# Reading the second weight flag inside the down projection, reordering VectorE's work for two batches, and storing batch 2 from VectorE

### What is the reference?

```python
ek = exp(min(k, 30)); ekv = ek * k              # v is k
nf, df = scan(a = a*decay + ekv), scan(b = b*decay + ek)     # forward in time
nb, db = the same scans, reverse in time
euk = exp(min(u + k, 30))
num = nf + nb - ekv + euk * k
den = df + db - ek + euk
y = sigmoid(x) * num / max(den, 1e-8) * (0.8 + 0.2 * tf)
g = einsum('th,ih->ti', y, gate_w) * gate_s     # 256 -> 704
u = einsum('th,ih->ti', y, up_w) * up_s
out = x + einsum('ti,hi->th', silu(g) * u, down_w) * down_s
```

### What does the change do?

- TensorE: the down projection of batch 0 is taken out of the two forms of the program. Its first two tiles are issued before the wait for flag 1 and its register load, the tiles 2 to 4 after the load, and the last tile inside the chosen form.
- VectorE, batch 1: flag 1 is written right behind the backward scan; then den, the six hidden tiles of batch 0, num, the gate product, the next forward scan. Before it was den, num, gate product, flag, hidden tiles.
- ScalarE: tanh of batch 1 comes after the six silu of batch 0, not before them.
- GpSimd: starts its work on batch 2 without waiting for the gate product of batch 1; only the bonus product of batch 2 waits for it.
- Batch 2's result is no longer scaled on ScalarE and accumulated by GpSimd. VectorE computes it with the residual right ahead of batch 3's, and SyncE stores it plainly (256 KB); the early copy of x to the output has two batches, not three.

```diff
-            sp.dma_start(out[:, 0:B - 1], x_in[:, 0:B - 1]).then_inc(x_out_s, 16)
+            sp.dma_start(out[:, 0:B - 2], x_in[:, 0:B - 2]).then_inc(x_out_s, 16)
...
-            sp.wait_ge(res_s, 1)
-            sp.dma_start(out[:, B - 1, 0], res[:, 0]).then_inc(out_last_s, 16)
+            sp.wait_ge(res_s, HC)
+            sp.dma_start(out[:, B - 2], res[:, B % 2]).then_inc(out_s, 16)
+            sp.wait_ge(res_s, HC + 1)
+            sp.dma_start(out[:, B - 1, 0], res[:, (B - 1) % 2, 0]).then_inc(out_last_s, 16)
...
@@ gpsimd
+                if b == 2:
+                    pool.wait_ge(gated_s, 2)
                 pool.wait_ge(cap_s, b - 1)
                 nc.gpsimd.tensor_tensor(bonus[:, b % 2], euk[:, b], k[:, b], ALU.mult).then_inc(bonus_s, 1)
...
-                if b == 2:
-                    pool.wait_ge(gated_s, b)
-                else:
-                    gated(b - 1)
+                if b == 3:
+                    gated(2)
...
-            result(B - 2)
@@ scalar
-            tanhs(1)
             for b in range(1, B):
                 for j in range(NJ):
                     silu(b - 1, j)
+                if b == 1:
+                    tanhs(1)
...
-            scale_down(B - 2)
             for j in range(ON_POOL, NJ):
                 h_lead(B - 1, j)
-            act.wait_ge(res_s, HC)
+            act.wait_ge(res_s, 2 * HC)
@@ vector
-            def result():
+            def result(b):
                 for c in range(HC):
-                    dve.wait_ge(dn_s, B + c)
-                    nc.vector.scalar_tensor_tensor(res[:, c], down_bank(B - 1, c), col(C_DS + c), x[:, B - 1, c],
+                    dve.wait_ge(dn_s, b + 1 + (c if b == B - 1 else 0))
+                    nc.vector.scalar_tensor_tensor(res[:, b % 2, c], down_bank(b, c), col(C_DS + c), x[:, b, c],
                                                    ALU.mult, ALU.add).then_inc(res_s, 1)
...
-                sums(b)
                 if b == 1:
+                    weigh(1)
+                    den_sum(1)
+                    for j in range(NJ):
+                        hidden(0, j)
+                    num_sum(1)
                     gated(1)
-                    weigh(1)
-                for j in range(ahead, NJ):
-                    hidden(b - 1, j)
-                if b + 1 < B:
-                    forward(b + 1)
+                    forward(2)
...
-            result()
+            result(B - 2)
+            result(B - 1)
@@ tensor
-                down_whole(0)
+                down_whole(0, NJ, NF)
...
             pe.wait_ge(wd_s, 16)
+            down_whole(0, 2)
             pe.wait_ge(wd_hi_s, 16)
             pe.wait_ge(flag_s, 2)
             rests = pe.value_load(flag_i[0:1, 1:2], min_val=0, max_val=1)
+            down_whole(0, NF, 2)
             with pe.If(rests == 0):
                 program(wgu_hi, wd_hi, as_it_is)
```

More of the change, by code:

```diff
@@ L105, in build @@
         h_lo = sb("h_lo", [P, len(SPLIT), NF, T], F32R)
-        down_scaled = sb("down_scaled", [P, B - 1, HC, T])
-        res = sb("res", [P, HC, T])
+        down_scaled = sb("down_scaled", [P, B - 2, HC, T])
+        res = sb("res", [P, 2, HC, T])
         gu = [ps(f"gu{j}", [P, 2, T]) for j in range(NJ)]
@@ L119, in build @@
         out_last_s = sem("out_stored_last")
-        x_out_s, sum_s = sem("x_in_output"), [sem(f"out_accumulated{b}") for b in range(B - 1)]
+        x_out_s, sum_s = sem("x_in_output"), [sem(f"out_accumulated{b}") for b in range(B - 2)]
+        out_s = sem("out_stored")
         zeros_s, ones_s, guard_s = sem("zeros_ready"), sem("ones_ready"), sem("guard_ready")
@@ L182, in _ @@
             load(x, x_in, 3, x_in_s)
-            sp.dma_start(out[:, 0:B - 1], x_in[:, 0:B - 1]).then_inc(x_out_s, 16)
+            sp.dma_start(out[:, 0:B - 2], x_in[:, 0:B - 2]).then_inc(x_out_s, 16)
             sp.wait_ge(wd_s, 16)
             sp.dma_start(wd_hi[:, :, :].bitcast(F32), wd[:, :, :]).then_inc(wd_hi_s, 16)
-            sp.wait_ge(res_s, 1)
-            sp.dma_start(out[:, B - 1, 0], res[:, 0]).then_inc(out_last_s, 16)
-            for b in range(B - 1):
+            sp.wait_ge(res_s, HC)
+            sp.dma_start(out[:, B - 2], res[:, B % 2]).then_inc(out_s, 16)
+            sp.wait_ge(res_s, HC + 1)
+            sp.dma_start(out[:, B - 1, 0], res[:, (B - 1) % 2, 0]).then_inc(out_last_s, 16)
+            for b in range(B - 2):
                 sp.wait_ge(sum_s[b], 16)
+            sp.wait_ge(out_s, 16)
             sp.wait_ge(out_last_s, 16 * HC)
@@ L381, in _ @@
                 silu(B - 1, j)
-            scale_down(B - 2)
             for j in range(ON_POOL, NJ):
                 h_lead(B - 1, j)
-            act.wait_ge(res_s, HC)
-            act.dma_start(out[:, B - 1, 1], res[:, 1]).then_inc(out_last_s, 16)
+            act.wait_ge(res_s, 2 * HC)
+            act.dma_start(out[:, B - 1, 1], res[:, (B - 1) % 2, 1]).then_inc(out_last_s, 16)
         @block.vector
@@ L428, in bonuses, with den_sum @@
                                                ALU.min, ALU.mult).then_inc(bonus_s, 1)
-            def sums(b):
+            def den_sum(b):
                 p = b % 2
@@ L436, in sums, with num_sum @@
                                                ALU.min, ALU.add).then_inc(den_s, 1)
+            def num_sum(b):
+                dve.wait_ge(both_s, scans_before(b + 1))
                 dve.wait_ge(bonus_s, b + 1)
@@ L526, in _ @@
             backward(0, 1)
-            sums(0)
+            den_sum(0)
+            num_sum(0)
             gated(0)
@@ L541, in _ @@
                 backward(b)
-                ahead = 3 if b == B - 1 else 0
-                for j in range(ahead):
-                    hidden(b - 1, j)
-                sums(b)
                 if b == 1:
-                    gated(1)
-                    weigh(1)
-                for j in range(ahead, NJ):
-                    hidden(b - 1, j)
-                if b + 1 < B:
-                    forward(b + 1)
+                    weigh(1)
[3 more added lines that the diff above has]
+                    num_sum(1)
+                    gated(1)
+                    forward(2)
+                elif b == 2:
+                    den_sum(2)
+                    num_sum(2)
+                    for j in range(NJ):
+                        hidden(1, j)
+                    forward(3)
+                else:
+                    for j in range(3):
+                        hidden(2, j)
+                    den_sum(3)
+                    num_sum(3)
+                    for j in range(3, NJ):
+                        hidden(2, j)
                 quotient_parts(b)
@@ L598, in gate_up, with down_whole @@
                         total_lows(1)
-            def program(w_gu, w_dn, as_read):
[L601 to L612, removed]
+            def down_whole(b, tiles, first=0):
+                if b >= 1:
+                    pe.wait_ge(dscaled_s, HC * b)
+                for j in range(first, tiles):
+                    rows = P if j < NF else TAIL
+                    pe.wait_ge(hdn_s, NJ * b + j + 1)
+                    for c in range(HC):
+                        last = nc.tensor.matmul(dn[:, c], wd[0:rows, j, c * P:(c + 1) * P], hdn[0:rows, b % 2, j],
+                                                start=j == 0 and c == 0, stop=j == NF and c == HC - 1)
+                if tiles == NJ:
+                    last.then_inc(dn_s, 1)
+            def program(w_gu, w_dn, as_read):
                 def down_part(part, b, j, c, start=False, stop=False):
@@ L624, in down_part @@
                                             start=start, stop=stop)
-                down_whole(0)
+                down_whole(0, NJ, NF)
                 gate_up(1, w_gu, as_read)
-                down_whole(1)
+                down_whole(1, NJ)
                 gate_up(2, w_gu, as_read)
```

### Where does the old version spend its time?

How to read it: one execution, slowest core, us unless ns; L and a number is a source line. 1 busy time by engine, 2 the same in 40 slices (tenths; PEclk the granted TensorE clock), 3 DMA queues, 4 the chain that set the end, 5 groups by cost and what they waited for, 6 DMA issues and landing times.

```text
span 67.8 us, 897 instructions
## 1 busy us (share of the span) xinstructions
PE 44.5 (66%) x284; PEld 38.9 (57%) x284; DVE 55.0 (81%) x84; ACT 50.8 (75%) x90; POOL 22.1 (33%) x29
## 2 busy tenths in 40 slices
PE   0030000008997493999999999999999699998100
PEld 0020000006596492887799888599986699986000
DVE  0027999999999999999999999999995994996400
ACT  3438579999999999999987999293999916981000
POOL 3002000005000004999051799995025000963000
PEclk9999999999999999999999999999999999999997
DMA  0698999999989960000006500004700000004830
GB/s 0 177 185 203 414 407 399 417 291 340 267 147 382 433 278 7 0 0 0 0 10 65 89 10 0 0 0 19 126 10 0 0 0 10 0 0 29 177 105 8
DMA packets 3030, 8.48 MB, mean 125 GB/s; under 512 B 464, under 2 KB 720, under 8 KB 3024
## 3 DMA queue, kind: packets, MB, share of 16 engines
q1 hardware_dynamic: 2304, 7.47, 33.4%
q0 software_dynamic: 432, 0.79, 8.9%
q10 hardware_dynamic: 288, 0.14, 0.7%
HBM read 5.12 MB, written 1.84 MB: 103 GB/s over the span
## 4 chain that ended last, share of the span: by engine, by line
PE 38%; DVE 23%; ACT 18%; issue 6%; DMA 5%; POOL 2%; DVEq 1%
PE gu L591 20%; PE dn L608 17%; DVE fwd L411 5%; DMA chan<-chan_in 5%; ACT wjunk L326 4%; DVE ek L420 3%; DVE hdn L473 3%; DVE h_lo L482 2%; ACT lnd L297 2%; ACT L346 2%; POOL h_hi L247 2%; ACT rec L301 2%; ACT sg L310 1%; ACT dk L280 1%; DVE ek L507 1%
## 5 line engine op out<-in xcount | busy, mean ns | idle before, releaser
L608 PE MATMUL dn<-hdn,wd 128*128 128x256 f32 (+1 forms) x64 | 14.9, 385 | 1.2 <-DVE hdn L473 1.2
L608 PEld LDWEIGHTS dn<-hdn,wd 128*128 128x128 f32 (+1 forms) x64 | 11.7, 189 | 3.6 <-DVE hdn L473 1.4
L310 ACT ACTIVATE sg<-gu,gu_scale 128x256 f32<-128x256 f32 (+1 forms) x24 | 10.3, 473 | 3.9 <-PE gu L591 3.9
L591 PE MATMUL gu<-y_hi,wgu_hi 128*128 128x256 f32 x84 | 11.0, 286 | 0.6 <-DVE y_hi L455 0.6
L473 DVE SCALAR_TENSOR_TENSOR hdn<-gu,gu_scale,sg 128x256 f32<-128x256 f32 (+1 forms) x24 | 10.5, 475 | 1.1 <-ACT sg L310 0.9
L591 PEld LDWEIGHTS gu<-y_hi,wgu_hi 128*128 128x128 f32 x84 | 10.3, 189 | 1.8 <-DVE y_hi L455 1.0
L591 PE MATMUL gu<-y_lo,wgu_hi 128*128 128x256 f32 x88 | 11.0, 280 | 0.0
L574 PE MATMUL gu<-y_hi,wgu 128*128 128x256 f32 x8 | 4.0, 654 | 10.3 <-DVE y_hi L455 10.3
L591 PEld LDWEIGHTS gu<-y_lo,wgu_hi 128*128 128x128 f32 x88 | 10.5, 188 | 0.0
L420 DVE TENSOR_TENSOR_SCAN ek<-dk,fwd 128x1028 f32<-128x1028 f32 (+1 forms) x5 | 9.7, 1938 | 0.0
L411 DVE TENSOR_TENSOR_SCAN fwd<-dk,ek 128x1028 f32<-128x1028 f32 (+1 forms) x5 | 9.4, 1872 | 0.3
(11 more groups left out here) (67 smaller groups left out, 72.6 us busy)
## 6 DMA issues: line engine op xcount, KB each, us to landing
wgu<-wgu_in SPq DMA_DIRECT2D x2, 704.0 KB, 8.4
wgu_hi<-wgu SPq DMA_DIRECT2D x2, 704.0 KB, 4.8
k<-k_in SPq DMA_DIRECT2D x4, 256.0 KB, 6.2
x<-x_in SPq DMA_DIRECT2D x4, 256.0 KB, 7.9
wd<-wd_in SPq DMA_DIRECT2D x1, 768.0 KB, 6.6
out<-x_in SPq DMA_DIRECT2D x1, 768.0 KB, 9.0
wd_hi<-wd SPq DMA_DIRECT2D x1, 768.0 KB, 7.5
out<-down_scaled POOLq DMA_DIRECT2D x3, 256.0 KB, 4.5
```

The source lines that it names most:

```text
L310: nc.scalar.activation(sg[0:rows, j], gu[j][0:rows, 0], ACT.Silu, scale=gu_scale[0:rows, b, j:j + 1]).then_inc(sg_s, 1)
L591: last = nc.tensor.matmul(gu[j][:, s], w_gu[:, c, 2 * j + s], as_read(part[:, b % 2, c]), start=first and s == 0 and c == 0, stop=final an ...
L608: last = nc.tensor.matmul(dn[:, c], wd[0:rows, j, c * P:(c + 1) * P], hdn[0:rows, b % 2, j], start=j == 0 and c == 0, stop=j == NF and c = ...
```

### How long did it take before?

| what | value |
|---|---|
| time, median of 3 | 69.6 us |
| time of the profiled execution | 69.65 us |
| span of the profiled execution | 67.8 us |
| TensorE (PE) busy | 44.5 us (66%) |
| VectorE (DVE) busy | 55.0 us (81%) |
| ScalarE (ACT) busy | 50.8 us (75%) |
| GpSimd (POOL) busy | 22.1 us (33%) |
| one hidden tile on DVE, mean | 475 ns |
| chain that ended last | PE 38%, DVE 23%, ACT 18%, issue 6%, DMA 5%, POOL 2% |
| accumulating store of one batch, 256 KB, issue to landing (median) | 4.5 us |
| last two stores, 128 KB each, issue to landing | 2.3 us (SyncE's queue), 3.8 us (ScalarE's queue) |

### Faster or slower?

Faster: a run takes 0.9% less time than it did.

| | before | after |
|---|---|---|
| time, median | 69.56 us (7 runs, 69.38 to 69.67) | 68.87 us (7 runs, 68.66 to 69.20) |
| ratio | | 0.991, 95% interval 0.989 to 0.994 |
| time of the profiled execution | 69.65 us | 68.66 us |
| span of the profiled execution | 67.8 us | 66.8 us |

The account below looks back on a forecast made before the run. VectorE, without a gap in batch 1, was taken to limit the early start, and the accumulating store to delay the end. Terms: -0.15 (start) + 0.35 (VectorE) - 0.6 (store) = -0.4 us, giving 69.2 us, range 68.4 to 69.9.

Parts of the forecast that it names:

- TensorE's earlier start, carried on by 0.15 us: Down projection of batch 0: TensorE starts 1.15 us earlier; only about 0.15 us passes VectorE's hidden tiles of batch 1.
- Two more operations on VectorE, 0.35 us: Before batch 3's result: two added operations overrun VectorE's 0.54 us gap by 0.34 us; entered as +0.35 us.
- The store, 0.6 us taken back: Kernel end: without batch 2's accumulating store the last stores land sooner; 0.6 of a 1.5 us difference taken back.
- The one engine's share (0.06): DMA after 66 us: one engine of sixteen still works, put on the accumulation ahead of ScalarE's store.
- The strongest way to the other side: Last stores: ScalarE's queue or three stores cause slow landing; end about 70.0 us; slower by over 0.5% given 0.25.

### Why was the prediction right, and where its terms were off?

The prediction was 69.2 us, with 68.4 to 69.9 as the range and faster as the likeliest outcome. Measured were 68.87 us against 69.56 before, a ratio of 0.991 (0.989 to 0.994). The direction and the range held; the gain, 0.4 us forecast, is 0.69 us.

**The main cause** is that batch 2's accumulating store is gone from the end of the kernel. It kept the DMA engines busy (0.94 at only 82 GB/s from 62 to 63 us) up to the moment when the last two stores were to be written. With only that part of the change made (batch 2's result on VectorE, plain store, front untouched) the kernel had a ratio of 0.990 (0.987 to 0.994): the whole gain. With the store left on GpSimd and only its addition dropped, which leaves x out of batch 2, the ratio was 0.980 (0.974 to 0.986). An accumulating store took 1.96 to 2.10 us of all sixteen engines for 262 KB, the plain one 0.64 us. Both last stores had landed 3.8 and 4.2 us after ScalarE's issue in the two profiles with the accumulation, and 2.8 and 3.2 us in the two with the plain store on VectorE's result.

The gain falls on one DMA engine of sixteen. The other fifteen finished the last stores at 65.38 us before and at 65.59 us after the change; the sixteenth finished at 66.90 us before and at 65.93 us after. It had its share of the stores left when a 16 KB packet of the instruction queue ended, at 65.84 and 66.06 us in the two profiles with the accumulation near the end, and between 64.22 and 64.90 us in the four without. That this packet sits on the late engine is read from equal distances in six profiles, and how the accumulation delays it stays open. The Trainium skill (DMA: Bandwidth & Descriptors, Queues, rings and completion order) says that each DMA engine takes turns between the queues that have work for it. By that rule a store gets only a part of an engine while the accumulation runs there; the packets in the trace do not name their engine, so no run here shows that sharing.

**TensorE's earlier start, carried on by 0.15 us.** The first half was right: the down projection of batch 0 was freed of its 1.17 us wait and began at 25.64, where 26.03 had been forecast (0.24 us of the difference is an earlier start of the whole execution). That little of this passes VectorE in batch 1 was right too. The 0.15 us was mis-sized: it came from taking the first hidden tile as ready at 38.04 and TensorE's start at 38.19 as TensorE's own lateness. In every profile the down projection of batch 1 begins 0.62 to 0.64 us after VectorE begins the tiles, with TensorE 1 us early or not; the 0.15 us is the handover from one engine to the other. The front of the change alone had a ratio of 1.000 (0.997 to 1.003).

**Two more operations on VectorE, 0.35 us.** As a delay of the last issue this was right and nearly so in size: 0.27 us with only the end of the kernel changed, 0.30 us in the full change, each with its own start taken out. They fill the 0.54 us gap ahead of batch 3's result and overrun it. That the kernel's time grows by as much is not shown: in both kernels the late DMA engine was held by the instruction packet until well after the last stores' first packets had begun on the others (64.90 against 63.90 us with only the end changed, 64.22 against 63.63 us in the full change).

**The store, 0.6 us taken back.** This step carried the forecast. Its cause was right, its size too small, and the way to the size wrong. The last landing came 1.0 us sooner after ScalarE's issue (mean of 3.8 and 4.2 us, against mean of 2.8 and 3.2). With the measured sizes the sum is 0.0 + 0.3 - 1.0 = -0.7 us, as measured; the last two terms belong together, since a landing time is counted from the issue, and a later issue has less of the late engine's wait in it. The 0.6 us was taken out of a difference of 1.5 us between the landing of ScalarE's store and SyncE's, put on the accumulation. There was no such difference. Both stores count up one semaphore, and 2.3 and 3.8 us are its 16th and 32nd increment; by their packets SyncE's store took 3.45 us and ScalarE's 3.40 us. The one engine's share (0.06) that worked on after 66 us was read as backlog of the accumulation; its packets ended at 64.54 us at the latest, and what still ran after 66 us were the last two stores themselves. That the forecast came within its range on a size taken from these readings is luck.

**The strongest way to the other side**, that the slow landing belongs to ScalarE's queue or to three stores at once, is refuted for the queue: ScalarE's store took 2.42 us from its issue to its last packet and SyncE's 2.47 us, once nothing accumulated. Three stores at once do cost, though less than the accumulation did. Storing batch 2's scaled result plainly from SyncE already at 60.26, with no work added on VectorE and x left out of batch 2, took 68.40 us, 0.81 us below the kernel with only the end changed (69.21 us). The profiled executions differ by 0.68 us, and 0.65 us of that is the late engine's share of the 256 KB, which it writes ahead of the last stores in the one kernel (1.71 us from the instruction packet to the end) and had long written in the other (1.06 us).

### What carries over to other kernels?

An accumulating store occupies the DMA engines about three times as long as a plain one of the same size, and this is invisible while nothing else moves; it costs when the store that ends the kernel is issued while it runs (here the accumulation was issued at 60.74 us, its packets ran from 62.21 to 64.54 us, and the last stores were issued at 63.10 and 63.50). So let the last batches add their residual on an engine with a gap and store plainly, and store each as soon as it is there: 256 KB written together with the last stores cost 0.65 us here.

When several stores count up one semaphore, a profile's time from issue to landing does not belong to one of them. Look at the packets of each queue before calling one queue slow.

When TensorE waits for another engine further on, removing one of its waits upstream only lengthens the next: look at the next meeting point first, and hold the distance between the two starts (0.62 us here) against the same distance in another run before calling it lateness.

### What did the runs show of the hardware?

- The factor of 3.1 to 3.3 between accumulating and plain transfer at the same size (1.96 to 2.10 us against 0.64 us of all sixteen engines for 262 KB), and that GpSimd's queue is as fast as SyncE's for a plain 256 KB store (0.64 us against 0.68 us of engine time).
- With the register load behind two issued tiles, TensorE's 24 matmul records of the down projection took 5.54 us without a gap, 5.63 us before. With nothing queued, TensorE started 0.95 us after the flag was written (1.17 us in one of the four profiles with that order) and 1.02 us after VectorE began the hidden tiles, where 0.62 to 0.64 us passes without a flag to read. Behind queued work no cost of reading the flag is to be seen here.
- The last stores end on one late DMA engine in all six profiles, 0.3 to 1.7 us after the other fifteen. Its share starts to move when a 16 KB packet of the instruction queue, which took 0.93 to 1.83 us, has ended: 1.05 to 1.06 us ahead of the end with two 128 KB stores to write, 1.71 us with 256 KB more. What sets the moment of that packet was not tried.
- A 128 KB store took the same time from issue to last packet from SyncE's and from ScalarE's queue when only these two were left (2.26 and 2.21 us with GpSimd's store plain, 2.47 and 2.42 us with SyncE's early one). Issued 0.4 us behind 256 KB from SyncE's own queue, the issuing instruction of SyncE's 128 KB store took 1.43 and 1.85 us, otherwise 0.35 us.
